# A written-out order for the last steps of the attention, with output products in portions

### What is the reference?

```python
x = x + ln(attention(ln(x), wq, wk, wv, wo))      # 32 heads of 16, rotary, causal
x = x + ln(ffn_lora(ln(x), ...))                  # hidden 1376, rank-16 terms on gate, up and down
x = x + ln(mixer(ln(x), ...))                     # 4 layers, width 64, a decaying scan and an MLP
x = x + ln(ffn_q4(ln(x), ...))                    # hidden 1376, 4-bit weights with scales

def matmul_lora(x, w, a, b):
    return x @ w.T + (x @ a.T) @ b.T
# attention: out = softmax(causal(q k^T / 4)) v, then out @ wo
# ffn_lora: matmul_lora(silu(gate) * up, down), gate and up by matmul_lora
```

### What does the change do?

The last steps of the attention, behind the last `ONE`, are written out as a list, `TAIL`, with the score slots of each. Three tiles instead of four are multiplied with `wo` there; the fourth (tile 6) joins those behind. Their products are issued in four portions (`wo_part`, `wo`), with other steps between. The three loads of the low-rank operands are all issued early (before, the first two were), which needs another placement in SBUF, and the splits `side_hi` 0 to 2 and `side_lo` 0 and 1 stand in the list. `side_lo` 2, with the clearing of `lora_x` that was in `side_lo` 0, waits for `xt_lo` of the fourth tile. The estimates in the planner change with it, so that the order of all later steps is planned anew. The diff without the placement lines:

```diff
...
         ONE, TWO, TURN, FLIP, PV, PLACE, STACK, ALSO, LATE = range(9)
-        FIRST_WO = [tau for tau in range(NT) if ORD[tau] < TB]
-        THEN_WO = [tau for tau in range(NT) if ORD[tau] >= TB]
+        FIRST_WO = [0, 2, 4]
+        THEN_WO = [1, 3, 5, 6, 7]
         NPR = len(PAIRS)
         NQ = NPR // 2
-        def first_wo(n, part):
-            steps = (("o_turn", "o_hi", "o_lo"), ("wo",), ("y_wo",), ("y_stats", "y_rstd"), ("x_sum", "x_stats", "x_rstd"))[part]
-            return [(ALSO, (what,) + (0,) * (part > 2) + (FIRST_WO[n],), 0) for what in steps]
...
         three_pairs = sum(e[0] in (ONE, TWO, FLIP) for e in PERIODS[:tail])
-        OUTPUTS = [[(0, 0)], [(0, 1)], [(0, 2), (1, 0)], [(1, 1)], [(1, 2), (0, 3)], [(2, 0), (0, 4)], [(2, 1)], [(2, 2), (3, 0), (1, 3)]]
-        PERIODS, rest = PERIODS[:tail], PERIODS[tail:]
-        for n, e in enumerate(rest):
-            PERIODS.append(e)
-            for parts in OUTPUTS[n * len(OUTPUTS) // len(rest):(n + 1) * len(OUTPUTS) // len(rest)]:
-                PERIODS += [step for part in parts for step in first_wo(*part)]
-        PERIODS += first_wo(3, 1) + first_wo(3, 2)
+        TAIL = [(TWO, 29, 3, 1), ("o_turn", 0), (PV, 14, 2, 0), (TWO, 30, 0, 0), (TWO, 30, 3, 1), (PLACE, 31, 0, 0), (PV, 14, 3, 0),
+                ("wo", 0, 0), ("wo", 0, 1), ("o_turn", 1), (TWO, 31, 0, 0), (TWO, 31, 3, 1), ("side_hi", 0), ("wo", 0, 2),
+                ("wo", 0, 3), ("y_wo", 0), (TWO, 31, 1, 0), (TWO, 30, 1, 1), ("y_stats", 0), ("o_turn", 2), (PV, 15, 0, 0),
+                (PV, 15, 3, 0), ("wo", 1, 0), ("y_rstd", 0), ("x_sum", 0), ("wo", 1, 1), ("side_hi", 1), (TWO, 31, 2, 1),
+                (TWO, 30, 2, 0), ("x_rstd", 0), ("wo", 1, 2), ("wo", 1, 3), ("y_wo", 1), ("y_stats", 1), (PV, 15, 1, 0),
+                (PV, 15, 2, 0), (FLIP, 14, 0, 1), ("wo", 2, 0), ("side_hi", 2), (FLIP, 15, 0, 0), ("wo", 2, 1), ("side_lo", 0),
+                ("wo", 2, 2), ("wo", 2, 3), ("y_wo", 2), ("y_rstd", 1), ("side_lo", 1)]
+        PERIODS = PERIODS[:tail]
+        for what, g, *i in TAIL:
+            if what in (TWO, FLIP, PV, PLACE):
+                PERIODS.append((what, g, i[0]))
+                if what in (TWO, FLIP):
+                    ring[what, g, i[0]] = i[1]
+                continue
+            if what in ("side_hi", "side_lo"):
+                PERIODS.append((ALSO, (what, g), 0))
+                continue
+            tau = FIRST_WO[g]
+            steps = {"o_turn": [("o_turn", tau), ("o_hi", tau), ("o_lo", tau)], "wo": [("wo_part", tau, *i) if i != [KD - 1] else ("wo", tau)],
+                     "y_wo": [("y_wo", tau)], "x_sum": [("x_sum", 0, tau), ("x_stats", 0, tau)]}
+            PERIODS += [(ALSO, step, 0) for step in steps.get(what, [(what, 0, tau)])]
         tiles_of = defaultdict(list)
...
         TWOS = [e for e in RINGED if e[0] == TWO]
-        for n, e in enumerate(RINGED[three_pairs:]):
-            ring[e] = n % 2
         pv_nth = {e: n for n, e in enumerate([e for e in PERIODS if e[0] == PV])}
...
-        EARLY = [("side_in", 0), ("side_in", 1)] + [("w_in", 1, 0, m, c) for m in range(STAGED // 3) for c in range(3)]
+        EARLY = [("side_in", 0), ("side_in", 1), ("side_in", 2)] + [("w_in", 1, 0, m, c) for m in range(STAGED // 3) for c in range(3)]
         EARLY += [e for what, e, _ in PERIODS if what == ALSO]
...
         def o_bank(tau):
-            return bank[4 if tau in FIRST_WO else 4 + THEN_WO.index(tau) % 2]
+            return bank[4 if tau in FIRST_WO else 4 - THEN_WO.index(tau) % 2]
...
+        SIDE_AFTER = (("xt_lo", 0, 3),)
         def lora_tokens(ch):
...
             put("ACT", 0.65, "lora_xh", ch, after=(("lora_xa", ch),) + ((("gate_up", 1, 0, NM - 1, 1, 2),) if ch else ()), rank=0)
-            put("DVE", 1.5, "lora_x", ch, after=(("lora_xh", ch),), rank=0)
+            put("DVE", 1.5, "lora_x", ch, after=(("lora_xh", ch), ("side_lo", 2)), rank=0)
...
             put("DVE", 0.7, "o_lo", tau, after=(("o_hi", tau),))
-            put("PE", 2.9, "wo", tau, after=[("o_lo", tau)] + ([("y_wo", FIRST_WO[n - 1])] if n else []))
+            for k in range(KD - 1):
+                put("PE", 0.7, "wo_part", tau, k, after=[("o_lo", tau)] + ([("y_wo", FIRST_WO[n - 1])] if n else []))
+            put("PE", 0.7, "wo", tau, after=[("wo_part", tau, KD - 2)])
             put("ACT", 0.65, "y_wo", tau, after=(("wo", tau),), rank=0)
         for n, tau in enumerate(THEN_WO):
-            main(0.65, "o_turn", tau, after=(("o_lo", THEN_WO[n - 2] if n >= 2 else FIRST_WO[-1]), ("y_wo", FIRST_WO[-1])))
+            main(0.65, "o_turn", tau, after=(("o_lo", THEN_WO[n - 2] if n >= 2 else FIRST_WO[-1]), ("wo", FIRST_WO[-1])))
             put("ACT", 0.65, "o_hi", tau, after=[("o_turn", tau)] + ([("wo", THEN_WO[n - 2])] if n >= 2 else []), rank=0)
...
             put("ACT", 1.0 if i else 0.65, "side_hi", i, after=(("side_in", i),), rank=1)
-            put("DVE", 2.2 if i else 0.7, "side_lo", i, after=(("side_hi", i),), rank=2)
+            put("DVE", (0.7, 1.7, 3.2)[i], "side_lo", i, after=(("side_hi", i),) + SIDE_AFTER * (i == 2), rank=2)
         lora_tokens(0)
...
                         after(act, e, *last_down(*STEPS[r - RING]))
+                    else:
+                        after(act, e, "side_lo", 2)
                     nc.scalar.activation(h_hi[0:n, r % RING, :], hf[0:n, r % 2, :], ACT.Copy).then_inc(sem("h_hi"), 1)
...
                     if i[0] == 0:
-                        nc.vector.memset(lora_x[:, :, :].bitcast(F32), 0.0)
                         ins = nc.vector.tensor_tensor(lora_a_lo[:, :, :], a_raw[:, :, :], lora_a_hi[:, :, :].bitcast(F32), ALU.subtract)
...
                     else:
+                        nc.vector.memset(lora_x[:, :, :].bitcast(F32), 0.0)
                         for c, cols in enumerate((slice(0, F), slice(F, F + D))):
...
                     after(dve, e, "lora_xh", i[0])
-                    after(dve, e, "side_lo", 0)
+                    after(dve, e, "side_lo", 2)
                     if i[0]:
...
                         after(pe, e, "o_lo", FIRST_WO[-1])
-                        after(pe, e, "y_wo", FIRST_WO[-1])
                     for k in range(KD):
...
                     ins.then_inc(sem("o_turn"), 1)
-                elif what == "wo":
+                elif what in ("wo_part", "wo"):
                     tau = i[0]
-                    after(pe, e, "o_lo", tau)
-                    pe.wait_ge(sem("wo_split"), 2 * KD)
-                    if tau in FIRST_WO:
-                        if tau != FIRST_WO[0]:
-                            after(pe, e, "y_wo", FIRST_WO[FIRST_WO.index(tau) - 1])
-                    elif two_before(tau) is not None:
-                        after(pe, e, "y_wo", two_before(tau))
-                    split_product(wo_bank(tau), lambda i, k: o_tile(tau, i)[:, k, :],
-                                  lambda i, k: W[i][:, 0, k, :], range(KD)).then_inc(sem("wo"), 1)
+                    ks = [i[1]] if what == "wo_part" else [KD - 1] if tau in FIRST_WO else range(KD)
+                    if ks[0] == 0:
+                        after(pe, e, "o_lo", tau)
+                        pe.wait_ge(sem("wo_split"), 2 * KD)
+                        if tau in FIRST_WO:
+                            if tau != FIRST_WO[0]:
+                                after(pe, e, "y_wo", FIRST_WO[FIRST_WO.index(tau) - 1])
+                        elif two_before(tau) is not None:
+                            after(pe, e, "y_wo", two_before(tau))
+                    ins = split_product(wo_bank(tau), lambda i, k: o_tile(tau, i)[:, k, :], lambda i, k: W[i][:, 0, k, :], ks,
+                                        start=ks[0] == 0, stop=ks[-1] == KD - 1)
+                    if what == "wo":
+                        ins.then_inc(sem("wo"), 1)
                 elif what == "xt":
...
```

More of the change, by code:

```diff
@@ L92, in sandwich @@
             qk = sb(at, "qk", [P, 2, NT, D])
+            sb(at, "beside_v", [P, 8])
             v = sb(at, "v", [P, NT, H * (HD + 1) + 32 - (HD + 1)])
-            sb(at, "beside_w", [P, 16])
+            sb(at, "beside_w", [P, 8])
             w_hi = sb(at, "w_hi", [P, 3, KD, D], F32R)
@@ L119, in sandwich @@
         with ff:
-            off = sb(ff, "off", [P, NT])
+            sb(ff, "beside_raw", [P, 8])
             raw = sb(ff, "raw", [P, STAGED, D])
@@ L123, in sandwich @@
             wgu_lo = sb(ff, "wgu_lo", [P, 4, KD, P], F32R)
-            negmean, shift_x = (sb(ff, name, [P, NT]) for name in ("negmean", "shift_x"))
+            lora_a_hi = sb(ff, "lora_a_hi", [P, KD, P], F32R)
+            lora_a_lo = sb(ff, "lora_a_lo", [P, KD, P], F32R)
+            off, negmean, shift_x = (sb(ff, name, [P, NT]) for name in ("off", "negmean", "shift_x"))
             carry = sb(ff, "carry", [P, 4, DEPTH])
             off_tmp = sb(ff, "off_tmp", [P, 3, NT])
-            lora_a_hi = sb(ff, "lora_a_hi", [P, KD, P], F32R)
-            lora_a_lo = sb(ff, "lora_a_lo", [P, KD, P], F32R)
```

(6 more changed lines are left out.)

### What did one profiled run look like?

How to read it: one execution, slowest core, us unless ns; L and a number is a source line. 1 busy time by engine, 2 the same in 40 slices (tenths; PEclk the granted TensorE clock), 3 DMA queues, 4 the chain that set the end, 5 groups by cost and what they waited for, 6 DMA issues and landing times.

```text
span 772.5 us, 13049 instructions
## 1 busy us (share of the span) xinstructions
PE 728.8 (94%) x4471; PEld 538.2 (70%) x4471; DVE 519.3 (67%) x1138; ACT 396.6 (51%) x698; POOL 463.3 (60%) x677
## 2 busy tenths in 40 slices
PE   8999899999998878989999999999989999999995
PEld 7888455555554557867777878786877877688884
DVE  6986677777776289776759766888977666820114
ACT  5321488888887455425234545534555644553411
POOL 4635334543353225946477877958896795894833
PEclk9999999999999999999999999999999999999998
DMA  9004865556750022764762543435354231252301
GB/s 331 15 1 117 286 192 175 152 174 191 233 200 2 1 105 67 240 215 150 252 202 66 160 143 120 149 116 162 82 165 121 76 90 41 69 153 80 100 1 54
DMA packets 56994, 101.39 MB, mean 131 GB/s; under 512 B 13728, under 2 KB 17312, under 8 KB 55008
## 3 DMA queue, kind: packets, MB, share of 16 engines
q1 hardware_dynamic: 53392, 81.88, 34.9%
q0 software_dynamic: 3072, 18.09, 6.6%
q10 hardware_dynamic: 464, 0.59, 0.3%
HBM read 74.58 MB, written 27.00 MB: 131 GB/s over the span
## 4 chain that ended last, share of the span: by engine, by line
PE 68%; DVE 11%; POOL 8%; ACT 5%; issue 4%; DMA 3%; SPq 1%; DVEq 0%; ACTq 0%; POOLq 0%
PE psum L1697 21%; PE psum L1717 13%; PE psum L1541 7%; PE psum L1817 5%; PE psum L1804 4%; PE psum L1597 4%; PE psum L1511 2%; POOL wgu_lo L872 2%; PE psum L1748 1%; POOL h_lo L877 1%; PE psum L1601 1%; POOL rstd L852 1%; POOL wd_lo L872 1%; PE psum L1796 1%; PE psum L1740 1%
## 5 line engine op out<-in xcount | busy, mean ns | idle before, releaser
L1697 PE MATMUL psum<-xt_hi,wgu_hi 128*128 128x512 f32 (+1 forms) x352 | 140.8, 400 | 0.0
L1697 PE MATMUL psum<-xt_hi,wgu_lo 128*128 128x512 f32 (+1 forms) x352 | 139.2, 396 | 0.0
L1697 PE MATMUL psum<-xt_lo,wgu_hi 128*128 128x512 f32 (+1 forms) x352 | 138.5, 393 | 0.0
L872 POOL TENSOR_TENSOR wgu_lo<-raw,wgu_hi 128x512 fp32r<-128x512 f32 (+1 forms) x88 | 117.3, 1337 | 25.6 <-ACT wgu_hi L1052 24.9
L1466 DVE TENSOR_REDUCE negmax<-psum 128x2 f32<-128x512 f32 (+3 forms) x128 | 98.9, 821 | 36.1 <-PE psum L1601 35.9
L922 POOL TENSOR_SCALAR_AFFINE_SELECT probs<-probs 128x256 f32<-128x256 f32 x128 | 52.2, 408 | 103.0 <-ACT probs L1112 101.4
L1112 ACT ACTIVATE probs<-psum 128x1024 f32<-128x1024 f32 (+3 forms) x128 | 87.7, 704 | 29.0 <-PE psum L1804 26.7
L1052 ACT ACTIVATE wgu_hi<-raw 128x512 fp32r<-128x512 f32 (+1 forms) x88 | 54.4, 618 | 67.6 <-PE psum L1697 33.8
L1337 DVE TENSOR_TENSOR hf<-sg,psum 128x512 f32<-128x512 f32 (+1 forms) x44 | 30.0, 682 | 85.7 <-PE psum L1697 59.7
L872 POOL TENSOR_TENSOR wd_lo<-raw,wd_hi 128x512 fp32r<-128x512 f32 (+1 forms) x44 | 60.2, 1374 | 40.6 <-ACT wd_hi L1059 40.6
L1697 PEld LDWEIGHTS psum<-xt_hi,wgu_lo 128*128 128x128 f32 (+1 forms) x352 | 65.4, 186 | 15.5 <-issue 0.6
(11 more groups left out here) (223 smaller groups left out, 1546.1 us busy)
## 6 DMA issues: line engine op xcount, KB each, us to landing
raw<-full SPq DMA_DIRECT2D x60, 256.0 KB, 2.7
raw<-in_gu_t SPq DMA_DIRECT2D x40, 256.0 KB, 2.9
stage_w<-in_w SPq DMA_DIRECT2D x30, 256.0 KB, 3.0
full<-stage_w SPq DMA_DIRECT2D x30, 256.0 KB, 3.1
xt_hi<-turned POOLq DMA_DIRECT2D x7, 1024.0 KB, 5.3
xt_lo<-turned POOLq DMA_DIRECT2D x7, 1024.0 KB, 7.3
turned<-w_hi SPq DMA_DIRECT2D x52, 128.0 KB, 3.2
turned<-w_lo SPq DMA_DIRECT2D x26, 128.0 KB, 2.4
```

The lines of the kernel that those rows point to most:

```text
L872: nc.gpsimd.tensor_tensor(lo, src, hi.bitcast(F32), ALU.subtract).then_inc(sem("w_lo"), 1)
L1697: ins = nc.tensor.matmul(bank[q % 3][0:n, :], (wgu_hi, wgu_lo)[hi_w][:, q % 4, k, 0:n], XT[hi_x][:, k, ch * 512:ch * 512 + 512], start=ite ...
```

### How long did it take before?

| | before |
|---|---|
| time, median of 3 | 775.48 us (774.37 to 776.17) |
| profiled execution | 774.28 us, span 772.5 us |
| TensorE busy | 728.8 us, 94% |
| VectorE busy | 519.3 us, 67% |
| ScalarE busy | 396.6 us, 51% |
| GpSimd busy | 463.3 us, 60% |
| chain that ended last | TensorE 68%, VectorE 11%, GpSimd 8%, ScalarE 5%, issue 4%, DMA 3% |

### Faster or slower?

Run time went down by 1.1%.

| | before | after |
|---|---|---|
| time, median | 775.24 us (774.37 to 776.17, 4 runs) | 767.75 us (767.69 to 768.74, 4 runs) |
| ratio | | 0.9888, 95% interval 0.9854 to 0.9923 |
| profiled execution, span | 774.28 us, 772.5 us | 767.69 us, 765.9 us |
| TensorE busy | 728.8 us | 725.4 us |
| VectorE busy | 519.3 us | 522.0 us |

A forecast was written before the change was run, and what follows sets the result against it. The prediction took TensorE to bound the kernel where the change acts, standing idle between bursts. Its terms, -5 - 2.5 + 0.5 = -7 us of 775.5 us, gave 768.5 us, with a range of 763 to 774.5 us.

The forecast's parts named there:

- 5 us from filling the waits between transpose and product: In the attention's end, scores, PV and quarter products between each transpose and its product remove 5 of 7.8 us idle.
- 2.5 us from moving two splits and the clearing off VectorE's late queue: In the third stretch, splits moved into the scores' end and clearing behind the fourth tile save 2.5 of 4.1 us.
- 0.5 us for the clearing and the down factors' split behind the fourth tile: Behind the fourth tile, these two, 3.2 us together, run beside the 3 us token product and cost 0.5 us.
- Nothing for the early load: The prediction's sum has no term for issuing the down factors' load early.
- The strongest way to the other side: Behind the attention, replanned order: TensorE's waits for merged weights give back 7 us plus 3 us, 778.5 us; chance slower 0.11.

### Why was the prediction right?

**The cause.** The kernel went from 775.2 to 767.8 us because TensorE no longer stands still in the attention's last steps. From the end of the last row maxima's scores to the first gate product of the feed-forward block the trace shows 41.7 us instead of 53.6, 11.8 us less. Transposes stand well ahead of their products, the products are cut into quarters that fill the waits of the scores, the softmax and the last turning back of heads, and the fourth tile's product, moved behind, fills waits of the layer norms. With the transposes put straight in front of whole products, and all else kept, that stretch took 55.0 us and the kernel 782.1 us, 0.8% more than the kernel before. With the products whole but the transposes still ahead it took 47.2 us: of the 11.8 us, the portions carry 5.5 us, and the rest of the new order 6.4 us. That kernel's time was all the same 777.2 us, that of the kernel before on the same chip (777.3 us), because its trace lost 3.3 us in the 40 us ahead of the stretch and 3.9 us behind it.

**The sum.** The forecast was 768.5 us, from 5 us won in the attention's end, 2.5 us by earlier low-rank splits, and 0.5 us lost by the later clearing. The total was right to 0.8 us, but only the first term for the reason given; that the number came so near is luck.

- *5 us from filling the waits between transpose and product.* Right: from the end of the scores for the row maxima to the last turning back of heads, 5.5 us went for equal work, and TensorE's idle time there fell from 4.9 us to nothing, 2.8 us of it waits for a split operand. The prediction read one row, with a wait of 1.41 us, as the rule, that nothing stood between a transpose and its product. That holds for this row, which lies behind the last turning back; ahead of it 0.7 to 0.9 us of other steps stood between, and were too few. It also took transposes and portions together; the runs show that both count.
- *2.5 us from moving two splits and the clearing off VectorE's late queue.* This step failed. With the two splits put back behind the attention, the stretch up to the first gate product grew by 0.3 us; the clearing was not put back. Yet this part of the kernel, from the last turning back to the first gate product, gave 6.3 us for equal work, more than twice what was forecast. Of it 4.5 us are shorter waits and about 1.5 us the clock, which before the change fell behind the wait of 2.48 us and stayed at 2.4 GHz after it. What carried it under the written order is the move of the fourth tile's product, which the prediction left out: with that tile multiplied among the first ones again, the part took 33.7 instead of 26.6 us. The first normalisation waits for the last of the first products, so it starts earlier with three of them, and the moved product stands between the tiles that follow. Of these 7.0 us only 2.7 us reached the end of the trace. Moved alone in the kernel before, the tile shortened nothing there (55.5 us against 53.6 us, part of it at a lower clock): it pays with the written order. Whether the early splits would be worth more without the moved tile was not tried.
- *0.5 us for the clearing and the down factors' split behind the fourth tile.* Too small, and by another path than VectorE's queue. TensorE waited 1.5 us for `lora_x`, a wait that the kernel before does not have, but VectorE had done the clearing and the split by then and stood idle for 1.29 us right ahead of `lora_x`, waiting for ScalarE's copy `lora_x_hi`. That copy stood behind a normalisation, for which ScalarE waited 3.51 us for GpSimd (before, the copy stood ahead of it). GpSimd in turn was late: one of its short operations, mostly of 0.22 us, took 2.62 us while VectorE cleared and split, from 289.2 to 292.2 us. With the down factors' load issued behind the weights, and nothing else altered, the same waits came again (2.62, 3.51 and 1.30 us). After:

```profile
289.00 2.62 POOL L867 TENSOR_SCALAR ve<-mv 128x1 f32<-128x1 f32 x1 [0.86 <-DVE negmean L1298]
...
292.94 0.81 ACT L1018 ACTIVATE xn<-x,shift_x,rstd 128x512 f32<-128x512 f32 x1 [3.51 <-POOL shift_x L871]
293.66 0.57 ACT L1053 ACTIVATE lora_x_hi<-psum 128x512 fp32r<-128x512 f32 x1
...
294.32 1.51 DVE L1339 SCALAR_TENSOR_TENSOR lora_x<-lora_x_hi,low_rows,psum 64x512 fp32r<-64x512 f32 x2 [1.29 <-ACT lora_x_hi L1053]
```

Whether an earlier place for this split, or for the copy, would spare the wait was not tried.

- *Nothing for the early load.* Missed. The 944 KB of the down factors were queued ahead of the first weights, ScalarE waited 2.9 us instead of 0.9 us for a weight tile in the middle of the attention, and with it the softmax and TensorE. The 40 us ahead of the last steps took 41.5 instead of 38.4 us. With that one load issued behind the weights they took 37.6 us, and the fastest runs 764.8 us; in all eight kernels that were traced the stretch is 37.3 to 38.4 us without the load ahead of the weights and 41.5 to 42.4 us with it. ScalarE's wait, after:

```profile
217.89 0.63 ACT L1068 ACTIVATE wgu_hi<-raw 128x512 fp32r<-128x512 f32 x1 [2.94 <-DMA raw<-in_gu_t]
```

The Trainium skill, "DMA: Bandwidth & Descriptors", section on queues, rings and completion order, says that descriptors of one ring are consumed in ring order; the two traces agree, since the weights came later exactly when 944 KB stood ahead of them on the same issuing queue.

- *The strongest way to the other side: the later steps, planned anew, give back the gain.* They did in part: from the first gate product to the end the kernel took 474.6 instead of 472.5 us. The wait for `lora_x` is not what is left at the end: 90 to 100 us into that stretch the matmuls stand 1.0 us nearer to the first gate product than before the change. Then, at the last down products of the first half, TensorE waited for GpSimd, which split the next gate or up weights ahead of the hidden tile, and before the change behind it. The wait is 2.90 us after, 0.74 us before:

```profile
395.51 0.50 PE L1738 MATMUL psum<-wd_hi,h_hi 96*128 96x512 f32 x1 [2.90 <-POOL h_lo L893]
```

```profile
403.04 0.50 PE L1717 MATMUL psum<-wd_hi,h_hi 96*128 96x512 f32 x1 [0.74 <-POOL h_lo L877]
```

Behind it the granted clock was 0.83 in the 10 us from 394 us (before the change 1.00 from 400 to 410 us), and from there on the matmuls stand 2.0 to 2.4 us later than before the change.

So the interleaving and the moved tile gained 11.8 us, of which the span shows 6.6 us, and the total came out as forecast because a term too small (what follows the last turning back) met two costs that were not, or hardly, in the sum: 3.1 us ahead of the stretch and 2.1 us behind it. How much of the later 2.1 us belongs to the order alone stays open; no kernel had the old order of the later steps with the new list. That the later steps took from 468.8 to 476.4 us in the kernels traced shows that it goes with each plan.

### What carries over to other kernels?

Put the step that feeds a long product well ahead of it, and cut the product into portions that can stand between the steps of another chain: here transposes ahead with whole products gave 6.4 of the 11.8 us, the portions the rest, and one product moved alone little or nothing. When a load is issued earlier, look at what stood behind it on the same queue, and at which in-order engine will sit waiting for that. Compare stretches between the same marks in both traces before believing a sum that came out right: two of its terms may have been wrong in opposite directions.

### What did the runs show of the hardware?

TensorE's wait of 3.19 us behind the early load cost more than itself: its granted clock was 0.86 between 220 and 240 us, that is, part of that stretch ran at 1.2 and not 2.4 GHz. The four transposes of a turning back took 1.11 us there, and 0.63 us some 20 us later:

```profile
222.04 1.11 PE L1808 MATMUL psum<-ident,heads_t 128*128 128x128 f32 x4
...
243.80 0.63 PE L1808 MATMUL psum<-ident,heads_t 128*128 128x128 f32 x4
```

In the kernel before, the wait at this place was 1.12 us, the same four transposes took 1.09 us, and the granted clock was 0.95, so a shorter part was slow. With the load behind the weights the wait was 0.95 us, the transposes took 0.63 us, and the granted clock of the matching stretch was 1.00. The Trainium skill, "TensorE: Matmul & The Clock Gate", part 1, says that a throttled clock is the engine's default and activity releases it; the trace agrees, at 0.86 behind the wait of 3.19 us.

GpSimd's short operations took longer beside some of VectorE's. The first step of a normalisation, mostly 0.22 us, took 2.62 us beside a clearing of 0.91 us and a split of 2.19 us; before the change another of 0.19 us took 1.29 us beside the same split. What makes them slower no run here tests.
